# An embedding tower on one core: finer waits for the row gathers, and the id loads moved

### What is the reference?

```python
e = jnp.stack([tbl_0[ids[:, 0]], tbl_1[ids[:, 1]], ..., tbl_25[ids[:, 25]]], axis=1)
all_emb = jnp.concatenate([bottom_output[:, None, :], e], axis=1)      # 512 x 27 x 128
gram = jnp.einsum('bfd,bgd->bfg', all_emb, all_emb)
z = gram[:, _TRIU_I, _TRIU_J]                                          # 351 pairs
h = jnp.concatenate([z, r_bottom_output], axis=1)                      # 479
h = jnp.maximum(h @ W_top1 + b_top1, 0.0)                              # 512
h = jnp.maximum(h @ W_top2 + b_top2, 0.0)                              # 256
y = h @ W_top3
```

### Which lines change?

The waits of the gathers are made finer. A new semaphore `half_done` counts the upper parts of lookups. Gathers 5, 8, 11, ... 35 wait for one more upper part, gathers 7, 10, 13, ... 34 for one more whole lookup. Ten later gathers, 41 to 57, wait for grams and for parts of the layers. The load of `ids_sb` (what the gathers read) goes from ACT's queue to the head of SP's, the first `ids_bc` from SP's to ACT's. From the third table on, `ids_bc` is loaded for 125 partitions in place of 128.

```diff
-PACE_HOT = {5 + 3 * n: n for n in range(1, NO + 1)}
-PACE_GRAM = {45: 1, 48: 3, 51: 4, 57: 5}
+PACE = {4 + 3 * n // 2: ("half" if n % 2 else "hot", (n + 1) // 2) for n in range(1, 2 * NO)}
+PACE.update({41: ("gram", 1), 43: ("gram", 2), 44: ("gram", 3), 46: ("gram", 4), 48: ("l1", 1), 50: ("l1", 2),
+             52: ("l2", 1), 53: ("gram", 5), 55: ("l1", 3), 57: ("l1", 4)})
...
             def load_table(i):
...
-                sp.dma_start(ids_bc[:, a, 0, :], ids_t[i:i + 1, :].to_broadcast([P, B])).then_inc(idbc_in[a], 16)
+                n = P if i < 2 else OP
+                if i > 0:
+                    sp.dma_start(ids_bc[0:n, a, 0, :], ids_t[i:i + 1, :].to_broadcast([n, B])).then_inc(idbc_in[a], 16)
...
+            sp.dma_start(ids_sb[:], ids.rearrange("(p t) f -> p t f", p=P)).then_inc(ids_in, 16)
             load_table(0)
...
-                        if t * NG + s in PACE_HOT:
-                            pool.wait_ge(hot_done, PACE_HOT[t * NG + s])
-                        if t * NG + s in PACE_GRAM:
-                            pool.wait_ge(gram_done, PACE_GRAM[t * NG + s])
+                        if t * NG + s in PACE:
+                            stage, n_done = PACE[t * NG + s]
+                            pool.wait_ge({"half": half_done, "hot": hot_done, "gram": gram_done, "l1": l1_done, "l2": l2_done}[stage],
+                                         n_done)
...
         def _(act):
-            act.dma_start(ids_sb[:], ids.rearrange("(p t) f -> p t f", p=P)).then_inc(ids_in, 16)
+            act.dma_start(ids_bc[:, 0, 0, :], ids_t[0:1, :].to_broadcast([P, B])).then_inc(idbc_in[0], 16)
...
             def hot_table(i):
...
-                    nc.tensor.matmul(bank, upper_sb[0:OP, b, r, :], hot[0:OP, b, r, :],
-                                     start=(r == 0), stop=False)
+                    last = nc.tensor.matmul(bank, upper_sb[0:OP, b, r, :], hot[0:OP, b, r, :],
+                                            start=(r == 0), stop=False)
+                last.then_inc(half_done, 1)
```

More of the change, by code:

```diff
@@ L213, in tower @@
         hot_done = sem("hot_done")
+        half_done = sem("half_done")
         hot_out = [sem(f"hot_out{n}") for n in range(NPAIR)]
```

### What does the profiler show before the change?

How to read it: one execution, slowest core, us unless ns; L and a number is a source line. 1 busy time by engine, 2 the same in 40 slices (tenths; PEclk the granted TensorE clock), 3 DMA queues, 4 the chain that set the end, 5 groups by cost and what they waited for, 6 DMA issues and landing times.

```text
span 105.5 us, 2514 instructions
## 1 busy us (share of the span) xinstructions
PE 97.0 (92%) x980; PEld 81.0 (77%) x980; DVE 73.1 (69%) x161; ACT 61.8 (59%) x146; POOL 62.4 (59%) x69
## 2 busy tenths in 40 slices
PE   5999999599999999959999899979999989998982
PEld 2347888388888888838888799979899878997970
DVE  3199999997998999999940899970613913298210
ACT  4276429884984984934506879912671933196221
POOL 5277777777787777777777777777777600000000
PEclk9999999999999999999999999999999999999999
DMA  2999889978979756996111222111211100000000
GB/s 35 274 354 342 214 227 302 346 223 298 223 182 289 202 226 186 409 362 183 37 50 50 56 64 67 53 50 56 50 50 56 50 25 0 9 0 0 6 0 1
DMA packets 6495, 14.78 MB, mean 140 GB/s; under 512 B 1682, under 2 KB 2194, under 8 KB 6483
## 3 DMA queue, kind: packets, MB, share of 16 engines
q1 hardware_dynamic: 4418, 10.62, 31.9%
q0 software_dynamic: 1920, 3.94, 12.8%
q10 hardware_dynamic: 144, 0.05, 0.6%
HBM read 14.61 MB, written 0.00 MB: 139 GB/s over the span
## 4 chain that ended last, share of the span: by engine, by line
PE 42%; POOL 25%; DMA 10%; issue 9%; DVE 7%; ACT 4%; DVEq 0%
POOL emb L385 25%; PE gram_ps L562 12%; PE mlp_ps L591 8%; DMA emb<-in_tbl_dram,ids_sb 7%; DVE z_sb L268 6%; PE mlp_ps L631 4%; DMA ids_sb<-in_ids_dram 4%; PE turn_ps L543 3%; PE mlp_ps L567 3%; PE mlp_ps L525 2%; PE mlp_ps L530 2%; PE mlp_ps L639 2%; ACT z_sb L268 2%; PE gram_ps L525 2%; PE gram_ps L530 2%
## 5 line engine op out<-in xcount | busy, mean ns | idle before, releaser
L385 POOL DMA_INDIRECT emb<-in_tbl_dram,ids_sb x60 | 61.0, 1016 | 20.7 <-issue 17.4
L485 DVE TENSOR_SCALAR hot<-ids_bc,row_f 125x1024 fp32r<-125x1024 int32 x43 | 30.2, 761 | 1.4 <-PE gram_ps L530 0.8
L268 DVE COPY z_sb<-gram_ps 32x128 f32<-32x128 f32 (+1 forms) x64 | 17.0, 266 | 12.9 <-PE gram_ps L562 12.0
L268 ACT COPY z_sb<-gram_ps 32x128 f32<-32x128 f32 (+1 forms) x64 | 15.6, 244 | 8.3 <-PE gram_ps L562 7.2
L562 PE MATMUL gram_ps<-embT 128*64 128x56 f32 x512 | 16.2, 223 | 1.0 <-DVE z_sb L268 0.6
L562 PEld LDWEIGHTS gram_ps<-embT 128*64 128x64 f32 x512 | 15.5, 138 | 1.9 <-issue 1.2
L525 PE MATMUL gram_ps<-hot,upper_sb 125*128 125x512 f32 x64 | 16.6, 402 | 0.0
L530 PE MATMUL gram_ps<-hot,lower_sb 125*128 125x512 f32 x64 | 15.8, 390 | 0.0
L414 ACT CAST upper_sb<-tbl_sb 125x512 fp32r<-125x512 f32 (+1 forms) x22 | 12.9, 637 | 3.0 <-PE gram_ps L530 1.9
L530 PEld LDWEIGHTS gram_ps<-hot,lower_sb 125*128 125x128 f32 x64 | 12.0, 188 | 2.5
L490 DVE TENSOR_TENSOR lower_sb<-tbl_sb,upper_sb 125x1024 fp32r<-125x1024 f32 (+2 forms) x13 | 13.7, 1067 | 0.1
(11 more groups left out here) (50 smaller groups left out, 77.3 us busy)
## 6 DMA issues: line engine op xcount, KB each, us to landing
tbl_sb<-in_hot_tables_dram SPq DMA_DIRECT2D x9, 512.0 KB, 6.2
ids_bc<-in_ids_t_dram SPq DMA_DIRECT2D x11, 256.0 KB, 5.1
emb<-in_tbl_dram,ids_sb POOLq DMA_INDIRECT x60, 4.5
w1p_sb<-in_w_pairs_dram SPq DMA_DIRECT2D x1, 768.0 KB, 7.6
tbl_sb<-in_hot_tables_dram SPq DMA_DIRECT2D x1, 640.0 KB, 6.9
tbl_sb<-in_hot_tables_dram SPq DMA_DIRECT2D x2, 256.0 KB, 4.4
w_sb<-in_W_top_dram SPq DMA_DIRECT2D x1, 512.0 KB, 10.6
bot_sb<-in_bottom_t_dram SPq DMA_DIRECT2D x1, 256.0 KB, 6.9
```

The lines of the kernel that those rows point to most:

```text
L268: last = copy(dst.rearrange("p w b (k q) -> p w b k q", k=2), own)
L385: pool.indirect_dma_start(emb[:, t % 2, s, :], None, tbls[f], bass.IndirectOffsetOnAxis(ids_sb[:, t, f:f + 1], 0))\
L485: nc.vector.tensor_scalar(hot[0:OP, b, r:r + 2, :], ids_bc[0:OP, a, :, :], rows[0:OP, r:r + 1], None, ALU.is_equal).then_inc(hot_ready, 2)
```

### How long did it take before?

| what | value |
|---|---|
| time, median of 3 runs | 108.23 us |
| profiled execution, its own time | 107.26 us |
| its span | 105.5 us |
| PE busy | 97.0 us (92%) |
| DVE busy | 73.1 us |
| POOL busy, 60 gathers | 61.0 us, mean 1.016 us each |
| highest rate in a slice of a 40th of the span | 409 GB/s |
| `ids_bc` loads | x11, 256 KB each, median 5.1 us from issue to landing |
| table loads (`tbl_sb`) | x9, 512 KB each, median 6.2 us |
| gathers | median 4.5 us from issue to landing |
| idle of PE before transposes, ended by the DMA of a gather | 2.4 us |
| DVE one-hot tiles (L485) | x43, mean 761 ns |
| DVE remainders (L490) | x13, mean 1067 ns |

### Faster or slower?

Run time went up by 4.1%.

The changed kernel takes 112.34 us (median of 10 runs), the kernel before 108.02 us (median of 10): ratio 1.041, 95% interval 1.036 to 1.047. It is slower. Each ratio here compares executions in the faster of two states that the chip shows, with those of the kernel before measured beside them, so it can differ a little from the ratio of the medians. The profiled execution took 110.68 us, with a span of 108.8 us against 105.5; it is 1.7 us quicker than the median of its kernel, so the profile shows 3.3 of the 4.3 us.

What follows compares the result with a forecast made beforehand. TensorE, busy 92% of the span, was taken as the bound. Waits on the path summed to 0, the queue swap changed little, and 2% fewer bytes gave 108.2 us; 0.3 us for five engines made 108.5 us, range 106.8 to 110.4.

Steps and rivals of the forecast that it cites:

- the finer waits of the gathers hardly bind: Gathers on GpSimd: already run at its own pace, 1.02 us and 0.30 us of issue each; waits on the path sum to 0.
- the 0.6 us forecast: Gather 32 waits 0.6 us for the tenth upper part, in a batch not transposed before the lookups end at about 55.
- swapping the queues of the first two id loads changes little: Start of the kernel: both loads are issued together and lookups start behind the warm-up matmuls, so little changes.
- five engines might carry 50 KB of ids each: Id loads for 125 partitions: if on only five DMA engines, each carries 50 KB in place of 16.
- The term of 0.3 us: Put on the sum for the 125-partition id loads, because gathers partly don't bear the extra load on five engines.
- the claim that tables and ids bear it: Lookup loads: tables and ids have about 8 us from issue to use and land in 5 to 6.
- 26 GB/s per engine: Rate taken for each DMA engine, 409/16 = 26 GB/s, to price the 50 KB of ids on five engines.
- 1.3 us added to each lookup's transfers: Extra time on the five engines for each lookup of about 4 us, next to table and gather packets.
- The rival for a slower end: Gathers land 1 us later on loaded engines, two stalls grow to 2.2 us each: 110.2 us; slower by over 0.5%: 0.37.

### Why the kernel became slower, and where the prediction was wrong

**The main cause.** From the third lookup on, the ids are broadcast to 125 partitions in place of 128, and such a load runs on five DMA engines in place of 16. By the estimate below, each of the five then has more to carry for a lookup than it moves in the time of one, and tables and gathers come late with the ids. The 125-partition loads alone, made to the kernel before, gave 111.6 us (ratio 1.033, interval 1.024 to 1.041), where the whole change gave 112.34 us (1.041, 1.036 to 1.047). The whole change with 128 partitions put back took 107.97 us (0.999, 0.995 to 1.003). With the 125 partitions loaded as 112 and 13 it took 107.74 us (1.002, 0.997 to 1.006). With 126 partitions, which divide by 14, the kernel before took 108.8 us (1.008, 1.004 to 1.012).

**That it is five engines** is read from the packets of the queue q1: 4418 before, 4292 after. A load of ids has one packet per row and, it seems, one more per engine used. Nine loads with 3 rows and 11 engines less make 9 x 14 = 126 packets less, the number seen. 126 partitions on 14 engines gave the forecast 4382, and 112 + 13 partitions on 16 and 13 engines fit 4508. The Trainium skill ("DMA: Bandwidth & Descriptors", on why a DMA increments its semaphore by 16) takes the largest number up to 16 that divides the partitions; by that rule it is 5 for 125, 14 for 126, 13 for 13, and the traces agree with all three.

The times at which the trace records the increments of the loads' semaphores show it more directly, if an increment is taken as the end of one engine's share. A load of ids for 128 partitions has 16 increments by DMA. Each of the nine for 125 has six: one 0.5 to 0.8 us after the issue, too early for data, and five 6.0 to 10.3 us after it. With 126 partitions there are 15, with 112 + 13 there are 30 (16, and 13 and the early one). The tables, loaded for 128 partitions in every kernel, have 16. In the changed kernel, for the table load issued at 17.46 us, 11 of them come 3.6 to 4.4 us after the issue and five 10.1 to 10.7 us after it; for the same load before (issued at 17.13 us) all 16 come within 4.0 to 6.5 us. So five engines are late with their share, and 11 are done as early as before.

**What five engines cost.** On each of the five, a lookup now brings 512/16 = 32 KB of table, 250/5 = 50 KB of ids and, with three gathers of 64 KB, 12 KB of gathered rows: 94 KB, or 96,256 bytes. What an engine moves while busy can be read from the page of the kernel before: q1 moved 10.62 MB in 31.9% of 16 x 105.5 us, 19.7 GB/s. An estimate from these, made after the result, is 4.9 us per lookup; with the rate from the changed kernel's own page (10.36 MB in 32.4% of 16 x 108.8 us, 18.4 GB/s) it is 5.2 us. With 16 engines for the ids it is 60 KB, 3.1 us. The lookups of the kernel before need data every 4.2 us: seven remainders of VectorE lie between these two rows of its timeline in the kernel before,

```profile
19.43 1.21 DVE L490 TENSOR_TENSOR lower_sb<-tbl_sb,upper_sb 125x1024 fp32r<-125x1024 f32 x1
...
48.94 1.48 DVE L490 TENSOR_TENSOR lower_sb<-tbl_sb,upper_sb 125x1280 fp32r<-125x1280 f32 x1
```

which is (48.94 - 19.43)/7 = 4.22 us each, and in the changed kernel

```profile
19.81 1.21 DVE L497 TENSOR_TENSOR lower_sb<-tbl_sb,upper_sb 125x1024 fp32r<-125x1024 f32 x1
...
54.42 1.48 DVE L497 TENSOR_TENSOR lower_sb<-tbl_sb,upper_sb 125x1280 fp32r<-125x1280 f32 x1
```

(54.42 - 19.81)/7 = 4.94 us each, close to the estimate; with the 125-partition loads alone it was 5.17 us. So five engines became the bound of the lookup phase and it didn't help that the other 11 were done earlier, since the kernel waits for the whole of a table or a batch of gathers, the share on those five included: 512 KB tables, loaded as before, took 9.7 us to land in place of 6.2.

**How it reaches the end.** VectorE was some 5 us ahead of TensorE by the last lookup (its one-hot tiles began at 45.51 us, TensorE's matmuls with them at 50.69), and the slower supply ate into that lead (51.02 and 54.02 in the changed kernel). In the profiled execution of the changed kernel gathers came last: the four stalls of TensorE before transposes add up to 5.6 us in place of 2.4, which makes up most of the loss there. Of the 3.3 us by which the gather behind the last stall landed later, 2.85 are a later issue by GpSimd, and that part isn't shown to come from the loads: with the 125-partition loads alone the same gather was issued at 40.27 us, with all of the change but these loads at 40.18, in the changed kernel at 41.87 (39.02 before). With the 125-partition loads alone the ids came last and cost about as much. So the experiments make the five loaded engines the cause, but what ends last differs between the profiled executions. Issuing these ids one lookup earlier, at the same bytes per engine, didn't hide it: 114.07 us, with VectorE's wait for ids gone, ScalarE waiting 17.6 us for tables and a lookup still every 5.01 us. That run separates too little throughput from too late an issue.

**Point by point.**

- That the finer waits of the gathers hardly bind, and put nothing on the path, was right for the time. With everything of the change but the 125 partitions the ratio is 0.999. In the changed kernel one gather waited 0.9 us more than usual, for the tenth lookup's upper part, close to the 0.6 us forecast, and in a batch that was needed later.
- That swapping the queues of the first two id loads changes little was right within that same run; the queues and the waits were not tried apart.
- That five engines might carry 50 KB of ids each was the right mechanism, named but priced too low. The term of 0.3 us for it was 3.7 us (the 125-partition loads alone) to 4.4 us (the whole change with and without them). The step that failed is the claim that tables and ids bear it, because they have about 8 us from issue to use and land in 5 to 6. Under the new load tables landed in 9.7 us (median) and ids in 6.6 to 10.3.
- Why it failed: the price was taken at 26 GB/s per engine, from the highest slice of the page, and as 1.3 us added to each lookup's transfers, which was then set against their slack. What the five engines have to carry per lookup was not added up. At 26 GB/s even that sum, 96,256 bytes, gives 3.7 us and seems to fit into 4; at the 19.7 GB/s that a busy engine does over the whole run it is 4.9 us and doesn't fit. Past that point a delay doesn't stay at 1.3 us, it piles up: VectorE lost 0.7 us on each of seven lookups, 5.1 us in all.
- The rival for a slower end (gathers 1 us late, TensorE's two stalls grow to 2.2 us each, 110.2 us) had the right sign and the right place. It counted two stalls where four came, and it left out ids and tables.
- The range ended at 110.4 us, below the measured 112.34.

### What carries over to other kernels?

Before trimming a DMA's partition count, look at its divisors: three rows less out of 128 put a load on 5 engines instead of 16 and cost 3 to 4%, while splitting it into 112 and 13 cost nothing measurable. Price such a load per engine and per period of the pipeline, with all else that these engines carry and with the rate of a busy engine over the run, not that of the best slice. Where the sum was longer than the period, as here, an earlier issue of one transfer only moved the wait to another.

### What was not expected of the hardware?

**Issuing a gather took longer while other loads ran.** In the kernel before, the gathers 0 to 25, issued while tables and ids were loading, took GpSimd 1.06 us each in the mean; the last 20, when only gathers ran, 0.94 us. The changed kernel had 1.17 and 0.96 us, with single gathers of up to 2.26 us (1.76 before) and 64.7 us for all 60 (61.0 before). Gather 0 started at 4.74 us before and at 4.78 in the changed kernel, gather 25 at 39.02 and 41.87, with the usual 0.30 us between all of them, so nearly all of the 2.85 us by which gather 25 was issued later is longer gathers. The loads on five engines alone don't explain it: with them as the only change the first 26 gathers took 1.08 us each, and with all of the change but them 1.09 us. Each of these is one profiled execution. What GpSimd waits for inside the instruction isn't shown.

**TensorE's clock fell after a short stall, once.** In the profile of the kernel with the ids loaded for 126 partitions (an execution of 109.92 us, the longest of its ten), TensorE waited 2.2 us for a gather. Windows of that execution (stretch, then busy us and instructions of each engine, granted clock, DMA share, GB/s):

```profile
core 0: us, PE busy (x) PEld busy (x) DVE busy (x) ACT busy (x) POOL busy (x), PEclk, DMA share, GB/s
...
19.50:21.70 2.20, 0.00 (x1) 0.00 (x0) 2.20 (x3) 1.67 (x1) 1.66 (x2) 1.00 1.02 265
21.70:25.80 4.10, 4.07 (x13) 3.41 (x14) 3.25 (x5) 2.25 (x4) 3.19 (x4) 0.58 1.00 272
25.80:29.70 3.90, 3.90 (x21) 3.18 (x20) 1.94 (x4) 1.99 (x4) 3.05 (x3) 1.00 0.72 216
```

From 21.7 to 25.8 us the granted clock averaged 0.58, so that most of this stretch ran at the lower level, 1.2 of 2.4 GHz; before, TensorE had been idle from 19.5 us on. Eight upper matmuls took 3.35 us there in place of about 2.1. In the changed kernel a stall of 2.13 us left the clock full. Eight of the ten runs with 126 partitions had a mean clock of 0.984 and not 1.0, two of the thirteen of the kernel before beside them. In this one execution the stall was followed by a loss beyond its own length; that a late gather brings the fall on is a guess, since only this profile shows one.
